# A vision tower on one core: norms, gate weights and class scores put in another order at the border of attention and experts

## The edit

In the attention of the last batch, PE does the class scores behind the next tile's scores and a low part's sums instead of ahead of them, and ACT does their exponentials one tile later. DVE takes the low parts 4 and 6 sooner, and the second norm's centre later (behind the last low part); ACT's square for that norm moves behind the first two gelus, DVE's variance behind the first gate weights, and its scaling behind that. In the expert stage, PE does the first output matmuls ahead of the transposes of the first gate weights, and DVE scales the third norm at step 3 instead of 4 (ahead of the term of the second pair) and does the second gate's weights at step 6 instead of 5 (behind the term of the third pair).

```diff
@@ -352,7 +352,7 @@
-        LAST_SIDE = {4: "class scores", 6: "first norms"}
+        CLASS_SCORES_AT, FIRST_NORMS_AT = 4, 6
         LOW_ON_VECTOR = {(0, 7), (1, 7), (2, 7), (3, 3), (3, 4), (3, 5), (3, 6), (3, 7)}
@@ -639,6 +639,8 @@
                         project_queries_hi(B, batch_cols(B - 1), SEQ)
                     elif b == B - 1 and t == 3:
                         square(N2, 128, TILES)
+                    elif b == B - 1 and t == TILES - 2:
+                        class_exponentials()
                     elif b == B - 1 and t == TILES - 1:
                         take_norm(0)
@@ -659,10 +661,6 @@
                         class_key(b + 1)
                     if b == B - 2 and t == TILES - 1:
                         values_hi(B - 1)
-                    elif b == B - 1 and t == 5:
-                        class_exponentials()
-                    elif b == B - 1 and t == TILES - 1:
-                        square(N2 + 1, 128, TILES)
             def class_exponentials():
@@ -741,6 +739,7 @@
             gelu(0, 0)
             gelu(0, 1)
+            square(N2 + 1, 128, TILES)
             for b in range(B):
                 for u in range(HT // 2):
                     for x in (2 * u + 2, 2 * u + 3):
@@ -1100,19 +1099,16 @@
             class_row_maxima()
             class_key_rows(B - 1)
             norm_variance(N2, 128, TILES)
-            low_parts(B - 1, 3, 4)
+            low_parts(B - 1, 3, 5)
             second_scale(0)
-            low_parts(B - 1, 4, 5)
-            second_centre(1)
-            low_parts(B - 1, 5, 6)
+            low_parts(B - 1, 5, 7)
+            norm_again(0)
+            low_parts(B - 1, 7, TILES)
             dve.wait_ge(cq_exp, 3)
             nc.vector.tensor_tensor(diagonal(Pzl), Pz32[:, :].rearrange("p (b t) -> p b t", b=B), diagonal(Pzh), ALU.subtract).then_inc(cq_split, 1)
-            low_parts(B - 1, 6, 7)
-            norm_again(0)
-            low_parts(B - 1, 7, TILES)
+            second_centre(1)
             gate_ranks(0)
-            norm_variance(N2 + 1, 128, TILES)
             normalise(B - 1)
             mine = h_tok[0:B, B * TILES, :]
@@ -1121,7 +1117,7 @@
             dve.wait_ge(cq_recip, 1)
             nc.vector.scalar_tensor_tensor(mine, ps[0:B, 7, 0:D], rcls[:, :], mine, ALU.mult, ALU.add).then_inc(cq_added, 1)
             gate_weights(0)
-            second_scale(1)
+            norm_variance(N2 + 1, 128, TILES)
             def split_sum(b):
@@ -1173,15 +1169,16 @@
                 if b == 0:
                     if u == 0:
+                        second_scale(1)
                         second_centre(2)
                     elif u == 2:
                         norm_variance(N2 + 2, 128, TILES)
                     elif u == 3:
                         norm_again(1)
-                    elif u == 4:
                         second_scale(2)
                     elif u == 5:
                         gate_ranks(1)
+                    elif u == 6:
                         gate_weights(1)
                 elif b < B - 1:
                     if u == 0:
@@ -1653,8 +1650,9 @@
                         class_key_row_turn(b)
                     if t == CLASS_AT[b]:
                         class_values(b)
-                    if not more and t in LAST_SIDE:
-                        beside(LAST_SIDE[t])
+                    if not more and t == FIRST_NORMS_AT:
+                        pe.wait_ge(cq_exp, 3)
+                        transposed_norm(0)
                     if 0 < t < TILES - 2:
                         if b and t == 1:
                             if b == 1:
@@ -1675,6 +1673,8 @@
                         gate(0)
                     if t > 0:
                         values_low(b, t - 1)
+                    if not more and t == CLASS_SCORES_AT:
+                        class_scores()
                     if more and t == TILES - 2:
                         if b + 2 < B:
                             class_key_turn(b + 2)
@@ -1725,6 +1725,7 @@
             def class_scores():
+                pe.wait_ge(mcls_ready, B)
                 for u in range(B * TILES):
                     for g, (KX, QX) in enumerate(((KA, QA), (KB, QB))):
                         nc.tensor.matmul(ps[:, 6, u:u + 1], KX[:, 128 * u:128 * u + 128], QX[:, CLS + u // TILES:CLS + u // TILES + 1],
...
@@ -1929,13 +1920,16 @@
                     if u + 1 < HT // 2 or b < B - 1:
                         hidden(b, u + 1)
                     if b == 0:
-                        beside_first(u)
+                        if u != 1:
+                            beside_first(u)
                     elif u != 2:
                         beside_experts(b, u)
                     if u > 0:
                         outputs(b, u - 1)
                     elif b:
                         outputs(b - 1, HT // 2 - 1)
+                    if b == 0 and u == 1:
+                        beside_first(u)
                     if b and u == 2:
                         beside_experts(b, u)
                     if b == 1 and u == 0:
```

More of the change, by code:

```diff
@@ L1760, in class_outputs @@
                 last.then_inc(ocls_done, 1)
[L1762 to L1770, removed]
             pe.sem_inc(hi_used, PART_RING)
```

## What the kernel has to compute

```python
h = h + attention(layernorm(h))          # softmax(QK/8 + bias) V, per batch
n = layernorm(h)
top_w, top_i = top_k(n @ Wg + bg, 2)     # the gate
w = one_hot(top_i) weighted by softmax(top_w)
for e in range(8):
    out += w[:, e] * (gelu(n @ W1[e] + b1[e]) @ W2[e] + b2[e])
h = h + out
```

## Baseline

| | us |
|---|---|
| median of 3 runs (lowest, highest) | 308.43 (308.02, 308.57) |
| the profiled execution: time, span | 308.17, 306.4 |
| busy PE, share of the span | 270.1, 88% |
| busy DVE, ACT, POOL | 190.1, 190.4, 125.1 |
| PE, share of the chain that ended last | 57% |
| DVE, ACT, POOL, share of that chain | 15%, 9%, 6% |

### Its profile

The page is one execution under the profiler, slowest core; times in us unless marked ns, Lnnn a source line. Parts: engine busy times, 40 slices in busy tenths (PEclk is TensorE's granted clock), DMA queues, the critical chain, the costliest instruction groups (busy, mean ns, idle before and its releaser), DMA issues.

```text
span 306.4 us, 6117 instructions
## 1 busy us (share of the span) xinstructions
PE 270.1 (88%) x2509; PEld 125.7 (41%) x2509; DVE 190.1 (62%) x361; ACT 190.4 (62%) x222; POOL 125.1 (41%) x89
## 2 busy tenths in 40 slices
PE   0899999998775898998968999599999999999994
PEld 0654525255552564664745322133233333224343
DVE  3273687957987777669789529327781476184144
ACT  1123717389577869689795675356677657764730
POOL 1004320968996884957504023511343313340330
PEclk9999999999999999999999999689999999999997
DMA  7999992000000100000000000000100010001001
GB/s 165 276 338 338 243 148 52 4 19 20 0 2 1 36 2 2 2 3 0 4 0 2 1 2 0 2 0 0 37 0 0 2 34 0 2 1 36 0 2 34
DMA packets 18263, 13.90 MB, mean 45 GB/s; under 512 B 7836, under 2 KB 17438, under 8 KB 18236
## 3 DMA queue, kind: packets, MB, share of 16 engines
q1 hardware_dynamic: 13588, 9.06, 12.6%
q10 hardware_dynamic: 4648, 4.46, 5.3%
HBM read 11.68 MB, written 1.05 MB: 42 GB/s over the span
## 4 chain that ended last, share of the span: by engine, by line
PE 57%; DVE 15%; ACT 9%; POOL 6%; issue 5%; DMA 5%; SPq 2%; DVEq 0%; ACTq 0%; POOLq 0%
PE ps L1820 17%; PE ps L1800 8%; DMA xs<-x_dram 5%; PE ps L1585 5%; PE ps L1802 4%; PE ps L1389 4%; POOL xs L1327 3%; PE ps L1604 3%; ACT xs L633 3%; PE ps L1830 2%; ACT xs L648 2%; PE ps L1556 2%; DVE xs L1170 2%; DVE mpart L949 1%; DVE xs L1056 1%
## 5 line engine op out<-in xcount | busy, mean ns | idle before, releaser
L1327 POOL TENSOR_TENSOR xs<-xs 128x1024 f16<-128x1024 f32 x24 | 52.8, 2213 | 19.4 <-ACT xs L648 19.2
L1359 POOL TENSOR_TENSOR xs<-xs 128x1024 f32<-128x1024 f32 x11 | 26.4, 2401 | 56.7 <-DVE xs L1170 56.7
L710 ACT ACTIVATE xs<-ps,b_sb 128x1024 f32<-128x1024 f32 x32 | 33.9, 1110 | 18.8 <-PE ps L1803 18.8
L1170 DVE TENSOR_TENSOR xs<-ps,xs 128x512 f32<-128x512 f32 x30 | 19.3, 684 | 40.9 <-PE ps L1820 27.4
L633 ACT ACTIVATE xs<-ps 128x1024 f16<-128x1024 f32 x32 | 33.3, 1041 | 8.5 <-PE ps L1585 8.4
L1820 PE MATMUL ps<-xs,w_sb 128*64 128x512 f32 x128 | 32.6, 632 | 4.1 <-DVE xs L1170 4.1
L949 DVE TENSOR_REDUCE mpart<-ps 128x1 f32<-128x512 f32 x48 | 31.3, 689 | 6.8 <-PE ps L1556 6.8
L1800 PE MATMUL ps<-FA,WA 128*128 128x512 f16 x128 | 34.0, 387 | 1.2 <-DVE parts L1010 0.7
L1389 PE MATMUL ps<-xs,G 128*64 128x512 f32 (+1 forms) x160 | 32.9, 542 | 1.6 <-DMA xs<-x_dram 1.6
L648 ACT ACTIVATE xs<-ps 128x1024 f32<-128x1024 f32 x32 | 33.3, 1041 | 1.3 <-POOL xs L1327 0.8
L710 ACT ACTIVATE QB<-ps,b_sb 128x1024 f32<-128x1024 f32 x16 | 16.9, 1110 | 14.2 <-PE ps L1803 14.2
(11 more groups left out here) (234 smaller groups left out, 543.3 us busy)
## 6 DMA issues: line engine op xcount, KB each, us to landing
xs<-x_dram ACTq DMA_DIRECT2D x3, 1024.0 KB, 16.6
xs<-x_dram SPq DMA_DIRECT2D x3, 1024.0 KB, 19.1
w1f<-w_dram SPq DMA_DIRECT2D x2, 512.0 KB, 16.5
out_dram<-h_tok SPq DMA_DIRECT2D x3, 256.0 KB
wf_sb<-wf_dram SPq DMA_DIRECT2D x1, 630.0 KB
xs<-x_dram SPq DMA_DIRECT2D x1, 576.0 KB, 9.1
xs<-x_dram ACTq DMA_DIRECT2D x1, 576.0 KB, 11.2
KA<-ktab_dram SPq DMA_DIRECT2D x4, 128.0 KB, 12.4
```

Source lines behind the costliest of these rows:

```text
L710: nc.scalar.activation(hid(x), banks(2 * (x % 2), 2), ACT.Gelu, bias=b1_sb[:, n:n + 1], scale=1.0 / WSCALE).then_inc(gelu_done, 1)
L1327: nc.gpsimd.tensor_tensor(Plo[:, t % PART_RING, :], P32[:, t % P_RING, :], Phi[:, t % PART_RING, :], ALU.subtract).then_inc(plo_done, 1)
L1359: nc.gpsimd.tensor_tensor(esum, esum, eterm, ALU.add).then_inc(sum_ready, 1)
```

## A guess before measuring

TensorE was taken to set the pace, losing time where VectorE comes late. Gains 3.6 + 2.2 + 1.3 + 0.65 + 0.35 = 8.1 us, 0.6 given back: 308.4 - 7.5 = 300.9 us, range 298.9 to 304.0.

## Timing with the edit

Run time went down by 2.4%.

| | before | after |
|---|---|---|
| median, us (lowest to highest, 4 runs each) | 308.23 (307.49 to 308.57) | 300.71 (300.31 to 300.97) |
| ratio, 95% interval | | 0.9758 (0.9736 to 0.978) |
| span of the profiled execution, us | 306.4 | 298.5 |

The kernel became 7.5 us faster, 2.4%; forecast were 7.5 us.

A forecast was written before the change was run, and what follows sets the result against it.

The forecast's parts named there:

- The wait: First expert batch, output matmuls: TensorE's whole 3.6 us wait for a VectorE term goes, by sooner scaling and later weights.
- The clock: Matmuls behind that wait, slow at a low granted clock: 1.8 us back, 2.2 us with the next group, an estimate.
- The transposes of the first gate's weights: First expert batch: TensorE's 1.3 us wait for these weights goes, with the output matmuls ahead of the transposes.
- Attention: Last attention batch: 0.65 us from the square leaving ScalarE's path, 0.35 us of ScalarE's 0.58 us wait.
- The 0.6 us given back: Second norm's variance, now behind the first gate weights, may make the third norm's square hold up a gelu: 0.6 us lost.
- The strongest way to end slower: Second gate weights late for their transposes, lower clock, 1.3 us stay, second norm adds 2 us: 309.4 us; slower 0.05.

## Looking back

### Why the prediction was right

The main cause of the 7.5 us is the wait of 3.6 us in which TensorE stood until VectorE made the third pair's term, together with the lower clock behind it: 6.6 of the 8.7 us that the traces show as gained before the last matmuls. VectorE was late because the third norm's scaling, the second gate's ranks and its weights stood ahead of that term. What the forecast did not see is that part of this row was not VectorE's own work: 2.0 us of it are a cast held up beside GpSimd (2.47 us; 0.43 at its new place), and 1.8 us VectorE idled for a step of GpSimd between ranks and weights. With the scaling in idle time and the weights behind the term the wait is gone. The two moves alone, put into the kernel before, took it from 309.4 to 302.1 us, ratio 0.976 (0.971 to 0.981); the change without them gave 0.989 (0.985 to 0.993).

- The wait, forecast at 3.6 us: right, and 0.4 us more, which TensorE had waited for the same gate's logits before it spread the next weights, went with it.
- The clock, forecast at 2.2 us: 2.5 in the traces. The eight output matmuls fell from 3.68 to 1.87 us and the four hidden ones behind them from 1.67 to 0.97. With TensorE kept at work through the wait by matmuls that it did not need, the eight took 1.94 us although the term came no sooner, so in these traces it was the idling that brought the lower of the two levels (the granted clock was 0.50 there). The Trainium skill, "TensorE: Matmul & The Clock Gate", Part 1, gives two levels, 1.2 and 2.4 GHz, and says that activity gives the higher one; around this wait the trace agrees, with 0.50 and 1.00. The times of that run show only 1.5 us of the 2.5 (0.5 to 2.4), and why the clock fell at other places is not shown.
- The transposes of the first gate's weights, forecast at 1.3 us with the outputs ahead of them: 1.4 by the traces, of which about 1.0 are the outputs' place, an estimate from the trace after, and the rest is put down to the weights, which came sooner with a variance of 0.69 us no longer ahead of them; no run parts the two.
- Attention, forecast at 1.0 us: 0.7. ScalarE came to the first gelu 1.1 us sooner (157.07 before, 155.46 after, less the 0.5 us between the executions): the square is out of its path, and it waits 0.81 us for the class token's scores, where it had waited 0.61 for them and 0.58 for the next tile's. But TensorE's first hidden units wait 1.5 us for ScalarE's last exponential, where they had waited 0.7 us for VectorE, and so began only 0.7 us sooner.
- The 0.6 us given back for a gelu held up by the third norm's square, after the second norm's variance came later: wrong. The square ended before the hidden units came, and the gelu behind it waited 0.20 us for TensorE alone. In the profiled execution 1.3 us were lost in another way, by the clock at the very end; a second profile of the same kernel had the full clock there and lost it in attention. By the traces 8.7 us were gained where 8.1 were forecast, and 1.3 given back where 0.6 were; the two errors cancel, so that the agreement to a tenth is partly luck.

The forecast credited the whole wait and its clock to the two moves together; the runs show that either of them brings most of it. With the weights ahead of the term again, the wait was 2.2 us and in its trace the clock did not fall: 302.2 us, ratio 0.981 (0.973 to 0.988). With the scaling behind the second term again, 0.2 us were waited for the term and 1.4 for the second gate's weights, at the full clock: 301.9 us, 0.976 (0.971 to 0.981). Half a remedy was worth more than half, because in these traces the shorter wait no longer cost the clock. What remains between these kernels and the whole change, 2.2 and 1.5 us by the traces up to the hidden units behind the third norm's transposes, is not resolved by the times.

The strongest way to end slower, that the second gate's weights come too late for their transposes, showed as a wait of 0.3 us in the trace after, at the full clock.

### What to carry to other kernels

An engine's order of work is to be read from the wait that its lateness causes: here one engine had nearly 4 us of idle time ahead of a piece of work and did it behind, on the path. A wait of the matmul engine can have a second price, a lower clock behind it (it did behind 3.6 us here, not behind 2.2), which is read from the duration of the same matmuls elsewhere in the trace; shortening such a wait can pay more than its length. Where the clock falls at several places from one execution to the next, parts of a change are better compared from one instruction to another in the traces than by the total.

### What the runs showed of the hardware

The clock is lost at places that change between executions of one kernel: among the last matmuls in one trace of the kernel after, at 88 to 96 us in the other. In seven of the eight traces it fell 1.5 to 6.0 us before the end of the span, and in three of them pairs of the last matmuls took twice as long. The execution's time goes with the clock, though not strictly: on one chip the kernel before took 307.13 us with a mean granted clock of 0.991, 310.50 with 0.978 and 309.89 with 0.967.

A small VectorE operation can be held up by GpSimd for its whole addition. VectorE's weights after, and GpSimd's timeline:

```profile
189.00 2.35 DVE L1042 SCALAR_TENSOR_TENSOR chosen<-rank,expd 128x64 f32<-128x64 f32 x1
191.39 0.17 DVE L1043 TENSOR_SCALAR csum<-csum 128x8 f32<-128x8 f32 x1
```

```profile
188.91 2.36 POOL L1356 TENSOR_TENSOR xs<-xs 128x1024 f32<-128x1024 f32 x1 [0.24 <-DVE xs L1166]
```

The operation on 64 elements, 0.22 us where GpSimd rests, ends 0.08 us after GpSimd's (191.35 and 191.27). It is the weights' place behind the term that puts them beside this addition, and without the hold-up they would have ended about 2.1 us sooner, ahead of the transposes that waited 0.3 us for them; this was not tried. In the kernel before, the third norm's cast was held up in the same way, 2.47 us from 184.22, where it took 0.43 after, with GpSimd at rest:

```profile
183.67 2.73 POOL L1359 TENSOR_TENSOR xs<-xs 128x1024 f32<-128x1024 f32 x1 [5.34 <-DVE xs L1170]
```

The change saves this, but in exchange an operation of the ranks that takes 0.23 us alone (L1025) took 1.75 beside GpSimd's addition at 181.08. The Trainium skill, "SBUF — State Buffer", section "Who interferes with whom", says that a VectorE instruction with two inputs in SBUF contends with a GpSimd instruction that reads SBUF, and that the second to start is blocked until the first ends; the trace agrees for the operation of 2.35 us, which began 0.09 us behind GpSimd's.
